# Turning attention's row maxima and row sums on TensorE before they are split and inverted

## The diff under test

The f32 maxima are turned as they are, into 16 rows of 128 in `bank`; VectorE then splits them there into three bf16 parts, in four operations of 16x128, with the remainders written back into the PSUM bank. The row sums are turned uninverted, and the reciprocal is the operation that reads them out of the bank. The waits follow.

```diff
-    rows_t = sb(st, "rows_t", [3 * UNITS, P], BF16)
+    rows_t = sb(st, "rows_t", [UNITS, 3, P], BF16)
...
+    turned = bank[0:UNITS, 0:P]
...
# SyncE
-                sp.dma_start(rows_d[hf].rearrange("s (a n) -> (s a) n", n=P), rows_t[:]).then_inc(rows_out, 16)
+                sp.dma_start(rows_d[hf].rearrange("s (a n) -> a s n", n=P), rows_t[:]).then_inc(rows_out, 16)
...
# ScalarE
-                                wait_from(act, inv_ready, half - 1)
+                                wait_from(act, full["inv"], half - 1)
...
# VectorE: split_maxima (at place 23) and invert_sums (at place 25) are gone
                 elif kind == "rows":
-                    last = nc.vector.tensor_copy(rows_t[:], bank16[0:3 * UNITS, 0:P])
+                    nc.vector.tensor_copy(rows_t[:, 0, :], turned).then_inc(max_split, 1)
+                    dve.wait_ge(max_split, 3 * c + 1)
+                    nc.vector.tensor_tensor(turned, turned, rows_t[:, 0, :], ALU.subtract).then_inc(max_split, 1)
+                    dve.wait_ge(max_split, 3 * c + 2)
+                    nc.vector.tensor_copy(rows_t[:, 1, :], turned).then_inc(max_split, 1)
+                    dve.wait_ge(max_split, 3 * c + 3)
+                    last = nc.vector.tensor_tensor(rows_t[:, 2, :], turned, rows_t[:, 1, :], ALU.subtract)
                 elif kind == "inv":
-                    last = nc.vector.tensor_copy(inv_t[:], bank[0:UNITS, 0:P])
+                    last = nc.vector.reciprocal(inv_t[:], turned)
...
# TensorE
                 elif kind == "rows":
-                    pe.wait_ge(max_split, 4 * (2 * j + 1 + n) + 4)
-                    last = nc.tensor.transpose(bank16[0:6 * UNITS, 0:P],
-                                               max_parts[:].rearrange("p s u -> p (s u)"), ident16[:])
+                    pe.wait_ge(max_ready, UNITS * (2 * j + n) + 2 * UNITS)
+                    last = nc.tensor.transpose(turned, neg_max[:, 1 - n], ident[:])
                 elif kind == "inv":
-                    pe.wait_ge(inv_ready, 2 * j + 2 + n)
-                    last = nc.tensor.transpose(bank[0:UNITS, 0:P], row_inv[:], ident[:])
+                    pe.wait_ge(sum_ready, UNITS * (2 * j + n) + 2 * UNITS)
+                    last = nc.tensor.transpose(turned, row_sum[:, 1 - n], ident[:])
```

More of the change, by code:

```diff
@@ L700 @@
 DONE_AT = 1
-SPLIT_AT, INVERT_AT = 23, 25
 QK_AT = [[(0, 3), (3, 3)], [(0, 3), (2, 3)]]
@@ L754, in layers @@
     ident = sb(st, "ident_l", [P, P])
-    ident16 = sb(st, "ident16", [P, P], BF16)
     w_qk = sb(st, "w_qk", [P, P])
@@ L770, in layers @@
     row_sum = sb(st, "row_sum", [P, 2, UNITS])
-    row_inv = sb(st, "row_inv", [P, UNITS])
-    max_rest = sb(st, "max_rest", [P, UNITS])
-    max_parts = sb(st, "max_parts", [P, 6, UNITS], BF16)
-    rows_t = sb(st, "rows_t", [3 * UNITS, P], BF16)
+    rows_t = sb(st, "rows_t", [UNITS, 3, P], BF16)
     inv_t = sb(st, "inv_t", [UNITS, P])
@@ L790, in layers @@
     bank = ps(st, "bank", [P, HALF])
-    bank16 = bank[:].bitcast(BF16)
+    turned = bank[0:UNITS, 0:P]
     x1_buf = [t[:].rearrange("p h n -> p (h n)").bitcast(F32).rearrange("p (t n) -> p t n", t=CT)
@@ L820, in layers @@
     max_split = sem(st, "max_split")
-    inv_ready = sem(st, "inv_ready")
     rows_out = sem(st, "rows_out")
@@ L1226, in _ @@
         def _(dve):
-            nc.vector.memset(max_parts[:], 0.0)
             dve.wait_ge(consts_in, 16)
-            nc.vector.tensor_copy(ident16[:], ident[:]).then_inc(const_ready, 1)
+            nc.vector.nop().then_inc(const_ready, 1)
             def split(j, n, second):
@@ L1271, in maximum @@
                                         axis=AX.X, negate=True).then_inc(max_ready, 1)
[L1273 to L1290, removed]
             def conv(j, hf, n):
@@ L1370, in step @@
                             maximum(2 * j + hf + ahead, (hf + ahead) % 2, unit)
[L1371 to L1375, removed]
                         if m == 0 and h == DONE_AT and (attn if hf else post):
```

## What the kernel has to compute

```python
q, k, v = jnp.split(qkv, [KEY_DIM, 2 * KEY_DIM], axis=2)
attn = jax.nn.softmax(jnp.einsum('bhdn,bhdm->bhnm', q, k) * SCALE, axis=-1)
out = jnp.einsum('bhdj,bhij->bhdi', v, attn).reshape(b, c, h, w)
```

## The kernel as it stood

| what | before |
|---|---|
| time, median of 3 runs | 4952.44 us |
| the profiled execution: its own time, its span | 4949.37 us, 4947.6 us |
| mean granted TensorE clock | 0.934 |
| TensorE busy | 4194.0 us (85%) |
| VectorE busy | 3821.2 us (77%) |
| ScalarE busy | 3719.8 us (75%) |
| chain that ended last, shares | TensorE 39%, issue 19%, VectorE 16%, ScalarE 10% |
| copy to `rows_t`, 48x128 bf16, 96 times | 14.6 us, 152 ns each |
| transpose of the inverses, idle before it until `rows_t` is copied | 92.4 us, 120 times |

### Profiler output for the unedited kernel

How to read it: one execution, slowest core, us unless ns; L and a number is a source line. 1 busy time by engine, 2 the same in 40 slices (tenths; PEclk the granted TensorE clock), 3 DMA queues, 4 the chain that set the end, 5 groups by cost and what they waited for, 6 DMA issues and landing times.

```text
span 4947.6 us, 70526 instructions
## 1 busy us (share of the span) xinstructions
PE 4194.0 (85%) x17522; PEld 1494.0 (30%) x17522; DVE 3821.2 (77%) x4911; ACT 3719.8 (75%) x6655; POOL 2379.4 (48%) x3621
## 2 busy tenths in 40 slices
PE   3798788888898888889889888988988888898887
PEld 1233222332232233223323322322332332233234
DVE  7895487878888887887888788787878878787732
ACT  1221398888888888888888888888888888888842
POOL 6300005436544743654574365456437445643754
PEclk9898799999999999999999999999999999999988
DMA  5324323112121211222122121211312121121135
GB/s 208 138 116 176 92 48 65 34 28 43 27 46 27 39 35 25 48 52 40 33 35 38 24 46 27 40 33 32 67 26 46 27 39 33 25 46 26 21 143 201
DMA packets 128912, 283.50 MB, mean 57 GB/s; under 512 B 31088, under 2 KB 37744, under 8 KB 121712
## 3 DMA queue, kind: packets, MB, share of 16 engines
q1 hardware_dynamic: 128624, 280.95, 23.6%
HBM read 189.76 MB, written 91.10 MB: 57 GB/s over the span
## 4 chain that ended last, share of the span: by engine, by line
PE 39%; issue 19%; DVE 16%; ACT 10%; POOL 3%; DVEq 1%; ACTq 1%; DMA 0%; POOLq 0%; SPq 0%
PE pv_ps L1501 9%; PE bank L1469 8%; PE max_ps L1516 8%; PE s_ps L1487 7%; DVE neg_max L1270 6%; ACT max_ps L1203 5%; ACT prob L1193 3%; DVE att L1308 2%; PE bank L1451 2%; PE bank L1423 2%; DVE hid L1351 1%; PE bank L1443 1%; ACT hid L1180 1%; POOL z L1098 1%; DVE max_rest L1278 1%
## 5 line engine op out<-in xcount | busy, mean ns | idle before, releaser
L1270 DVE TENSOR_REDUCE neg_max<-max_ps 128x1 f32<-128x1024 f32 x1536 | 1868.4, 1217 | 449.2 <-PE max_ps L1516 401.4
L1193 ACT ACTIVATE prob<-s_ps 128x512 f32<-128x512 f32 x3072 | 1761.2, 614 | 527.9 <-PE s_ps L1487 480.4
L1203 ACT ACTIVATE max_ps<-max_ps,neg_max 128x1024 f32<-128x1024 f32 x1536 | 1696.1, 1104 | 86.0 <-DVE neg_max L1270 84.1
L1487 PE MATMUL s_ps<-q_st,k_st 99*128 99x512 bf16 x3072 | 1219.3, 401 | 111.1 <-ACT prob L1193 101.2
L1516 PE MATMUL max_ps<-k_st,q_st 96*128 96x512 bf16 x3072 | 981.2, 403 | 237.5 <-ACT max_ps L1203 210.4
L1501 PE MATMUL pv_ps<-prob,v_t 128*32 128x512 f32 x6144 | 877.4, 645 | 1.0 <-ACT prob L1193 1.0
L1098 POOL TENSOR_TENSOR z<-tmp 128x256 f32<-128x256 f32 x144 | 101.0, 727 | 1453.0 <-DVE tmp L1359 1451.2
L1487 PEld LDWEIGHTS s_ps<-q_st,k_st 99*128 99x128 bf16 x3072 | 302.4, 99 | 1145.8 <-ACT prob L1193 890.9
L1046 POOL TENSOR_TENSOR tmp<-hid 128x512 f32<-128x512 f32 (+1 forms) x288 | 324.6, 1180 | 592.1 <-ACT hid L1180 577.7
L1308 DVE SCALAR_TENSOR_TENSOR att<-v,w_pe,att 128x496 f32<-128x496 f32 (+3 forms) x768 | 592.0, 771 | 0.1
L1469 PE MATMUL bank<-z,w_fc 128*128 128x256 f32 (+3 forms) x2304 | 516.4, 359 | 46.9 <-DVE v L1336 24.8
(11 more groups left out here) (125 smaller groups left out, 3842.4 us busy)
## 6 DMA issues: line engine op xcount, KB each, us to landing
parts_scratch<-parts SPq DMA_DIRECT2D x48, 768.0 KB, 3.6
q_st<-parts_scratch SPq DMA_DIRECT2D x288, 128.0 KB, 6.8
k_st<-parts_scratch SPq DMA_DIRECT2D x288, 128.0 KB, 7.2
xa<-in_x SPq DMA_DIRECT2D x32, 1024.0 KB, 7.8
norm<-inv_scratch SPq DMA_DIRECT2D x384, 64.0 KB, 2.0
x_scratch<-xa SPq DMA_DIRECT2D x16, 1024.0 KB, 4.1
x<-x_scratch SPq DMA_DIRECT2D x12, 1024.0 KB, 5.5
fc_freq_scratch<-fc_f SPq DMA_DIRECT2D x3, 3072.0 KB, 9.8
```

The source lines that it names most:

```text
L1193: nc.scalar.activation(prob[c % 2][:, h, :], s_ps[i % 2][:], ACT.Exp).then_inc(prob_ready, 1)
L1203: nc.scalar.activation(max_ps[unit % 2][:], max_ps[unit % 2][:], ACT.Exp, bias=neg_max[:, odd, unit:unit + 1], accum_out=row_sum[:, odd, u ...
L1270: nc.vector.tensor_reduce(neg_max[:, odd, unit:unit + 1], max_ps[unit % 2][:], op=ALU.max, axis=AX.X, negate=True).then_inc(max_ready, 1)
L1487: nc.tensor.matmul(s_ps[i % 2][:], k_st[u][0:KS, h, P * m:P * m + P], q_st[u][0:KS, h, HALF * hf:HALF * hf + HALF], start=True, stop=True) ...
```

## Expected

The prediction took in-order TensorE, busiest at 85% of the span, to stand still for late inputs or the bank; of 110 us won, with 40 to 70 us of waiting back, some 27 us would reach the end: 4925 us, range 4878 to 4965.

## Measured

Slower: a run takes 1.8% more time than it did.

The changed kernel takes 5042.99 us (median of 4 runs, 5031.38 to 5044.11), against 4952.23 us before: a ratio of 1.0176, 95% interval 1.0158 to 1.0193. It is slower by 91 us.

The account below looks back on a forecast made before the run.

Parts of the forecast that it names:

- The transpose of the maxima waits 110 us for the split, and this would nearly vanish.: Row-maxima transpose on TensorE: its 109.5 us wait, in 61 cases, for the last VectorE split operation should nearly vanish.
- VectorE's load would hardly change.: VectorE: loses about 212 us of operations and gains 200 us in the bank, two to four steps later.
- 40 to 70 us of waiting would come back behind it.: Inverse's transpose and the job directly behind it: the bank, held longer, should bring back some 40 to 70 us of waiting.
- So some 27 us would reach the end.: Whole kernel: of the 110 us won at the maxima transpose, some 27 us should show in the final time.
- The way to the other side that was named, at 4985 us: Bank held by long reciprocal and four chained operations: 160 us waiting against 110 won, part showing, 4985 us; slower 0.21.

## Looking back

### Why the prediction was wrong

The main cause of the measured loss is TensorE's clock. The change moves VectorE's work from ahead of the two transposes to behind them, where it holds the one PSUM bank. In every second image pass another bank job follows the inverse at once. In the first half of such a pass TensorE then stands idle for 0.54 us and, after 1.2 us of work, for 1.78 us until that job can start; this last wait was 0.53 us before the change. In the pass that was looked at, the granted clock fell to 1.2 GHz 0.6 us before the waiting job began, and its two matmuls took 2.07 us instead of 1.12. In the two stretches behind the inverse, over 22 such passes, the change cost 100 us, of which 66 us came with the lower clock. Seven unused matmuls put into that wait left its length as it was, and in these stretches the clock then never fell: the time went from 5042.99 to 4955.56 us, level with the kernel before in the same series of runs (ratio 0.9996, 0.9985 to 1.0008). In the profiles 59 us of that came in these stretches, and 28 us in the other passes, where the clock was lower for a shorter time too (303.8 us instead of 355.0).

Point by point:

- *The transpose of the maxima waits 110 us for the split, and this would nearly vanish.* The wait vanished, but it was misread and smaller. The 110 us are idle time of TensorE's weight loads. Its matmuls stood still for 70.8 us ahead of this transpose, and 65.1 us of that ended when VectorE had read out the bank's previous job, which came behind the split in VectorE's order. After the change it is 0.2 us, so that 71 us were won and not 110.
- *VectorE's load would hardly change.* Right: 3844.5 against 3821.2 us. The reciprocal over 128 elements, estimated at 1.0 us from those over 16 and 32, took 0.937 us, and the four bank operations 0.276 to 0.287 us against 0.27 estimated. The time of the reciprocal goes with the number of elements per partition: 240 ns for 16 and 937 ns for 128, a slope of (937 - 240) / 112 = 6.2 ns. The Trainium skill, "VectorE: DVE Perf Modes", in the section "First, the fixed hardware budget", says that the reciprocal runs as iterative-divide steps with a repeat count of 8. No run here shows that count.
- *40 to 70 us of waiting would come back behind it.* This step failed as a size: counted in loads and matmuls, as the 110 us were, the inverse's transpose waited 73.7 us more for the rows (92.4 to 166.1) and the jobs behind it 81 us more for the sums (18.5 to 99.6), 155 us in all; in matmuls alone it was 84 us against the 71 won. The two delays fall on the same jobs one after the other, and VectorE puts a 1.20 us maximum and a 0.71 us convolution tap between them.
- *So some 27 us would reach the end.* This step failed as a whole: it priced a wait by its length alone. At full clock the longer waits behind the inverse cost 33 us (0.69 and 0.83 us in each of 22 passes), and the clock that fell with them the other 66 us, in work that then ran at half speed. The sum had no term for it. The way to the other side that was named, at 4985 us, had the direction, the place and nearly the amount of waiting right (160 us against 155 measured), and was also priced in waits alone.

The two halves of the change were also run apart. Turning and splitting the maxima in the bank, with the sums inverted as before, took 4931.79 us, ratio 0.9948. That this gain of 27 us is the size that was forecast for the whole change is luck: in its profile the passes with a job right behind the inverse lost 38 us, and the other passes gained 52 us, with TensorE at 1.2 GHz in them for 314.0 us instead of 391.6. Inverting the sums out of the bank, with the maxima split as before, took 4998.55 us, ratio 1.0084; in its profile, of the fastest run (4983.99 us), the clock never fell in the stretches behind the inverse. Only together do the halves cost 1.76%. Copying the turned sums out of the bank before they are inverted took the whole change to 4972.08 us, ratio 1.0025, with the reciprocal as long as ever, so most of the loss hangs on how long the bank is held and not on VectorE's time, which was longer there (3878.7 us).

What stays open: why in the profiles the change of the rows alone let the clock fall in 15 of 22 passes, and that of the sums alone in none, although TensorE stands still for about 1.2 us ahead of the hidden layer's matmul in both; and why the passes without a job right behind the inverse ran at the lower clock for a shorter time when the others were kept busy.

### What to carry to other kernels

An operation moved from ahead of a transpose to behind it holds the transpose's PSUM bank for as long as it runs, and also for as long as its engine is busy with what stands before it in the queue; when a job stands right behind in the same bank, copy out first and compute afterwards (here from 1.76% over the kernel before to 0.25%). Take what TensorE loses in a wait from the rows of its matmuls: the idle time of the weight loads ahead of one transpose was 109.5 us, while the matmuls stood still for 70.8. Price a new wait of TensorE by what it does to the clock of the work behind it, not by its length: look at the granted clock of the stretch, and test it with matmuls that fill the wait and change nothing else. Few partitions with many elements each are dear for a reciprocal: 16x128 took 937 ns where 128x16, the same 2048 values, took 240 ns, and 941 ns when it read SBUF instead of the bank.

### What the runs showed of the hardware

The clock fell without any long standstill. In one pass of the changed kernel, TensorE did no work for 0.54 us and for 1.78 us of the 3.9 us ahead of the hidden layer's matmul (2842.01 to 2845.91), and the work that followed, from there to 2852.07, took nearly twice its usual time; in 21 of 22 such passes it fell, and with the second gap filled for 1.33 us it fell in none. The Trainium skill, "TensorE: Matmul & The Clock Gate", in the section "What's actually happening", says that the gate goes by how busy TensorE has been of late, and knows these two levels, 1.2 and 2.4 GHz. The records agree: they have 1 and 0.5 and nothing between. A last gap of 1.2 us, which both halves of the change have when made alone, gave no fall in 22 passes with the sums alone and a fall in 15 of 22 with the rows alone, so the length of that gap did not tell it here. Nor did all the standstill in the 3.9 us ahead of the job, 1.90 us with the sums alone and 1.87 us with the rows alone.

Small operations on 128 partitions can take far longer than their median in this kernel: the four splits of [128, 16] had medians of 172 to 380 ns and a longest of 1137 ns, while the four on 16 rows in the bank all took 276 to 287 ns on average and never more than 288. In the kernel before, 28 of the 96 of each split operation ran while GpSimd did nothing, and none of these took over 176 ns; the medians of the other 68, which ran beside work of GpSimd, were 534, 590, 175 and 585 ns. So the long ones go with GpSimd's work; no run changed that alone.
